# Local-attention layers: another order of the norm pieces, squares kept in the result's place, one lead-in stream with ScalarE copies

## The diff under test

Three things change in `stage_local`, for both layers and all cores. The look-back tiles and tile 0 form one stream (`lead`), in which a unit's projection goes ahead of the norm of the one before it and V comes among the last units; in this stream ScalarE, not VectorE, copies the projection to `raw`. The tiles beside attention (`beside`) have R, N and T in another order. The squares of K, and in the lead-in those of Q also, are written where the unit's result will stand, not in the single buffer `sqb`; Q's squares beside attention still use `sqb`. The scaling of the tables moves from the first R of a tile to its first T.

```diff
--- before.py
+++ after.py
@@ -1054,30 +1054,32 @@
         blocks = list(range(b0, b0 + nb))
         return [("V", p, tuple(blocks[i:i + 2])) for i in range(0, nb, 2)]
 
-    def first(p):
-
-        un = [(kq, j) for kq in (("k",) if p < 0 else ("k", "q")) for j in range(2)]
-        vb = values(p)
-        out = [("R", p) + un[0]]
-        for i in range(len(un)):
-            out.append(("R", p) + un[i + 1] if i + 1 < len(un) else vb.pop(0))
-            out.append(("N", p) + un[i])
-            if len(vb) > 1 and i == len(un) - 2:
+    def lead():
+
+        ps = list(range(-nh, 1))
+        un = [(p, kq, j) for p in ps for kq in (("k",) if p < 0 else ("k", "q")) for j in range(2)]
+        vb = [v for p in ps for v in values(p)]
+        out = [("R",) + un[0]]
+        for i, u in enumerate(un):
+            if i + 1 < len(un):
+                out.append(("R",) + un[i + 1])
+            else:
                 out.append(vb.pop(0))
-            out.append(("T", p) + un[i])
-        return out
+            out.append(("N",) + u)
+            if i >= len(un) - len(vb) - 1 and vb[1:]:
+                out.append(vb.pop(0))
+            out.append(("T",) + u)
+        return out + vb
 
     def beside(p):
 
         k0, k1, q0, q1 = ("k", 0), ("k", 1), ("q", 0), ("q", 1)
         v0, v1 = (values(p) + [None])[:2]
-        return [("R", p) + k0, ("N", p) + k0, ("R", p) + k1, ("T", p) + k0, ("N", p) + k1,
-                ("R", p) + q0, ("T", p) + k1, ("N", p) + q0, ("R", p) + q1, ("T", p) + q0,
-                v0, ("N", p) + q1, v1, ("T", p) + q1]
-
-    ev = []
-    for p in range(-nh, 1):
-        ev += first(p)
+        return [("R", p) + k0, ("R", p) + k1, ("N", p) + k0, ("T", p) + k0, ("R", p) + q0,
+                ("N", p) + k1, ("T", p) + k1, v0, ("N", p) + q0, ("R", p) + q1, ("T", p) + q0,
+                v1, ("N", p) + q1, ("T", p) + q1]
+
+    ev = lead()
     groups = [tile_groups(R, l, t) for t in range(NLQ)]
     units = [(t, hp, g) for t in range(NLQ) for hp in range(4) for g in groups[t]]
     begin = [units.index((t, 0, groups[t][0])) for t in range(NLQ)] + [len(units)]
@@ -1148,6 +1150,7 @@
     NKR = 13 if -(-R.T[l] // 128) == 13 else 12
     u_done = B.sem(f"lo{l}_unit")
     rawd = B.sem(f"lo{l}_raw")
+    rawl = B.sem(f"lo{l}_raw_lead")
     sqd = B.sem(f"lo{l}_sq")
     lnn = B.sem(f"lo{l}_norm_ln")
     rsd = B.sem(f"lo{l}_norm_rs")
@@ -1180,7 +1183,12 @@
             PLACE[ev] = len(BYPLACE)
             BYPLACE.append(ev)
 
-    NEV = [ev for ev in EV if ev[0] == "N"]
+    def in_place(p, kq):
+
+        return kq == "k" or p <= 0
+
+    NSQB = [ev for ev in EV if ev[0] == "N" and not in_place(ev[1], ev[2])]
+    NLEAD = sum(1 for ev in EV if ev[0] == "R" and ev[1] <= 0)
 
     def blocks(p):
         return HALO_BLOCKS[p] if p < 0 else LB[p][:2]
@@ -1219,6 +1227,22 @@
             s = PLACE[ev] % 3
             return B.ps[:, 2 * s:2 * s + 2, 0:w]
 
+        def result(p, kq, j, w):
+            if kq == "q":
+                return Qr[:, 2 * j:2 * j + 2, 0:w]
+            m0 = blocks(p)[0] % NKR
+            return Kr[:, 2 * j:2 * j + 2, m0 * 128:m0 * 128 + w]
+
+        def squares(p, kq, j, w):
+            return result(p, kq, j, w) if in_place(p, kq) else sqb[:, :, 0:w]
+
+        def wait_raw(eng, k):
+
+            if k < NLEAD:
+                eng.wait_ge(rawl, k + 1)
+            else:
+                eng.wait_ge(rawd, k + 1 - NLEAD)
+
         def release(eng, ev):
 
             i = PLACE[ev]
@@ -1227,7 +1251,7 @@
             old = BYPLACE[i - 3]
             k = NUM[old] + 1
             if old[0] == "R":
-                eng.wait_ge(rawd, k)
+                wait_raw(eng, k - 1)
             elif old[0] == "N":
                 eng.wait_ge(lnn, k)
             elif old[0] == "T":
@@ -1290,14 +1314,14 @@
                         r0, w = tile(p)
                         pe.wait_ge(sqd, k + 1)
                         for i in range(2):
-                            mm = pe.matmul(B.bank(s2 + i)[:, 0:w], B.hs2, sqb[:, i, 0:w],
+                            mm = pe.matmul(B.bank(s2 + i)[:, 0:w], B.hs2, squares(p, kq, j, w)[:, i, :],
                                            start=True, stop=True)
                         mm.then_inc(u_done, 1)
                     elif ev[0] == "T":
                         p, kq, j = ev[1:]
                         r0, w = tile(p)
                         o = l * 256 + (0 if kq == "k" else 128)
-                        pe.wait_ge(rawd, k + 1)
+                        wait_raw(pe, k)
                         for i in range(2):
                             mm = pe.matmul(B.bank(s2 + i)[:, 0:w], B.P2s[:, o:o + 128],
                                            raw[k % 2][:, i, 0:w], start=True, stop=True)
@@ -1362,7 +1386,13 @@
             def _(a):
                 for ev in EV:
                     k = NUM[ev]
-                    if ev[0] == "N":
+                    if ev[0] == "R" and k < NLEAD:
+                        r0, w = tile(ev[1])
+                        a.wait_ge(u_done, PLACE[ev] + 1)
+                        if k >= 2:
+                            a.wait_ge(outd, k - 1)
+                        a.copy(out=raw[k % 2][:, :, 0:w], in_=pset(ev, w)).then_inc(rawl, 1)
+                    elif ev[0] == "N":
                         p, kq, j = ev[1:]
                         r0, w = tile(p)
                         a.wait_ge(u_done, PLACE[ev] + 1)
@@ -1397,40 +1427,34 @@
 
             @block.vector
             def _(v):
-                seen = -NH - 1
                 v.memset(Vr[:, :, :, 64:128], 1.0).then_inc(one_d, 1)
                 for ev in EV:
                     k = NUM[ev]
                     if ev[0] == "R":
                         p, kq, j = ev[1:]
                         r0, w = tile(p)
-                        if p != seen:
-                            seen = p
+                        if k >= NLEAD:
+                            v.wait_ge(u_done, PLACE[ev] + 1)
+                            v.wait_ge(outd, k - 1)
+                            v.tensor_copy(out=raw[k % 2][:, :, 0:w], in_=pset(ev, w)).then_inc(rawd, 1)
+                        wait_raw(v, k)
+                        if ("N", p, kq, j) in NSQB[1:]:
+                            v.wait_ge(u_done, PLACE[NSQB[NSQB.index(("N", p, kq, j)) - 1]] + 1)
+                        v.tensor_mul(out=squares(p, kq, j, w), in0=raw[k % 2][:, :, 0:w],
+                                     in1=raw[k % 2][:, :, 0:w]).then_inc(sqd, 1)
+                    elif ev[0] == "T":
+                        p, kq, j = ev[1:]
+                        r0, w = tile(p)
+                        ct = tab[:, 0:1, 0:w] if kq == "k" else tab[:, 2:3, 0:w]
+                        st = tab[:, 1:2, 0:w] if kq == "k" else tab[:, 3:4, 0:w]
+                        dst = result(p, kq, j, w)
+                        if (kq, j) == ("k", 0):
                             wt = tile(p)[1]
                             v.wait_ge(tab_ld, 16 * (p + NH + 1))
                             v.tensor_scalar_mul(out=tab[:, 0, 0:wt], in0=tab[:, 0, 0:wt],
                                                 scalar1=B.pcol(l, PV_KS)).then_inc(tab_q, 1)
                             v.tensor_scalar_mul(out=tab[:, 2, 0:wt], in0=tab[:, 2, 0:wt],
                                                 scalar1=B.pcol(l, PV_QS)).then_inc(tab_q, 1)
-                        v.wait_ge(u_done, PLACE[ev] + 1)
-                        if k >= 2:
-                            v.wait_ge(outd, k - 1)
-                        v.tensor_copy(out=raw[k % 2][:, :, 0:w], in_=pset(ev, w)).then_inc(rawd, 1)
-                        v.wait_ge(rawd, k + 1)
-                        if k > 0:
-                            v.wait_ge(u_done, PLACE[NEV[k - 1]] + 1)
-                        v.tensor_mul(out=sqb[:, :, 0:w], in0=raw[k % 2][:, :, 0:w],
-                                     in1=raw[k % 2][:, :, 0:w]).then_inc(sqd, 1)
-                    elif ev[0] == "T":
-                        p, kq, j = ev[1:]
-                        r0, w = tile(p)
-                        ct = tab[:, 0:1, 0:w] if kq == "k" else tab[:, 2:3, 0:w]
-                        st = tab[:, 1:2, 0:w] if kq == "k" else tab[:, 3:4, 0:w]
-                        if kq == "k":
-                            m0 = blocks(p)[0] % NKR
-                            dst = Kr[:, 2 * j:2 * j + 2, m0 * 128:m0 * 128 + w]
-                        else:
-                            dst = Qr[:, 2 * j:2 * j + 2, 0:w]
                         v.wait_ge(u_done, PLACE[ev] + 1)
                         v.wait_ge(tab_q, 2 * (p + NH + 1))
                         if k > 0:
```

## What the kernel has to compute

```python
def _layer(x, wqkv, qs, ksc, wo, lg, lb, w1, b1, w2, b2):
    h = shift_token(x)
    q, k, v = jnp.split(h @ wqkv, 3, axis=-1)
    q, k, v = (to_heads(q), to_heads(k), to_heads(v))
    q = l2norm(q) * qs                    # t / clip(norm(t), 1e-12)
    k = l2norm(k) * ksc
    q, k = rotary_xpos(q, k)              # q*cos*scale + rotate_half(q)*sin*scale
    o = local_attention(q, k, v)          # (i < j) | (i > j + WINDOW) masked
    x = x + o.transpose(0, 2, 1, 3).reshape(b, n, INNER) @ wo
    ...
```

## Baseline

| | |
|---|---|
| median of 3 timed runs | 3035.21 us (3032.09 to 3279.03) |
| the profiled execution's own time | 3042.61 us |
| span of its slowest core (core 3) | 3041.0 us |
| spans of the even cores | 2988.3 to 2993.6 us |
| spans of the odd cores | 3029.4 to 3041.0 us |
| TensorE matmul busy, core 3 | 2638.7 us (87%) |
| VectorE busy | 1306.0 us (43%) |
| ScalarE busy | 1586.5 us (52%) |

### Its profile

The page is one execution under the profiler, slowest core; times in us unless marked ns, Lnnn a source line. Parts: engine busy times, 40 slices in busy tenths (PEclk is TensorE's granted clock), DMA queues, the critical chain, the costliest instruction groups (busy, mean ns, idle before and its releaser), DMA issues. The chain is left out here.

```text
span 3041.0 us, 46901 instructions; the slowest of 8 cores (2988.3 to 3041.0 us)
## 1 busy us (share of the span) xinstructions
PE 2638.7 (87%) x14658; PEld 1192.2 (39%) x14658; DVE 1306.0 (43%) x2333; ACT 1586.5 (52%) x2206; POOL 285.9 (9%) x446
## 2 busy tenths in 40 slices
PE   5989999989999999935577777999998777799996
PEld 2433333333333333311333344555554334455552
DVE  1223332323223222117656656544435665565436
ACT  0167668877789989906255557211111455621124
POOL 2000100010010000013100021001100000200200
PEclk9999999999999999965888888999999988799997
DMA  7143524144143132057300014222221000433402
GB/s 115 23 75 56 106 40 100 32 72 94 26 72 64 20 69 53 9 103 231 76 6 6 8 15 70 32 32 42 35 42 21 12 9 3 84 88 60 77 1 84
DMA packets 119702, 164.57 MB, mean 54 GB/s; under 512 B 11374, under 2 KB 85168, under 8 KB 119332
## 3 DMA queue, kind: packets, MB, share of 16 engines
q0 software_dynamic: 67904, 93.11, 20.5%
q1 hardware_dynamic: 51556, 68.36, 7.5%
HBM read 229.02 MB, written 28.24 MB: 85 GB/s over the span
## 5 line engine op out<-in xcount | busy, mean ns | idle before, releaser
L812 ACT ACTIVATE LA_ex<-psAll 128x768 bf16<-128x768 f32 (+3 forms) x1128 | 932.6, 855 | 205.7 <-PE psAll L728 128.9
L1779 ACT ACTIVATE LF_gl<-psAll,pvc 128x412 bf16<-128x412 f32 (+2 forms) x198 | 118.0, 596 | 597.2 <-PE psAll L1696 597.0
L728 PE MATMUL psAll<-LA_Q,LA_K 64*128 64x384 bf16 (+3 forms) x2256 | 393.7, 345 | 17.6 <-ACT LA_ex L812 9.9
L747 PE MATMUL psAll<-LA_ex,LA_V 128*65 128x384 bf16 (+3 forms) x1128 | 388.3, 344 | 0.1
L751 PE MATMUL psAll<-LA_ex,LA_V 128*128 128x384 bf16 (+3 forms) x1128 | 381.9, 339 | 0.3 <-DVE LA_nb L831 0.2
L1914 DVE SCALAR_TENSOR_TENSOR LF_h<-psAll,pvc,LF_gl 128x412 bf16<-128x412 f32 (+2 forms) x198 | 126.0, 636 | 433.0 <-ACT LF_gl L1779 422.1
L728 PEld LDWEIGHTS psAll<-LA_Q,LA_K 64*128 64x128 bf16 x2256 | 110.3, 93 | 402.2 <-issue 398.3
L1382 ACT ACTIVATE LL_ex<-psAll,bias_l 128x768 bf16<-128x768 f32 (+8 forms) x220 | 171.1, 801 | 121.4 <-PE psAll L1320 116.6
L842 DVE RECIPROCAL LA_rd<-LA_rd 128x384 f32<-128x384 f32 (+2 forms) x48 | 136.1, 2834 | 203.6 <-DMA LA_rd<-denspill 203.5
L1284 PE MATMUL psAll<-LXB,LWA 128*128 128x384 bf16 (+3 forms) x832 | 148.5, 343 | 57.7 <-PEq L921 25.4
L1886 DVE TENSOR_TENSOR LX<-LX,psAll 128x412 f32<-128x412 f32 (+2 forms) x360 | 187.2, 564 | 7.2 <-PE psAll L1675 7.1
(11 more groups left out here) (176 smaller groups left out, 3222.5 us busy)
## 6 DMA issues: line engine op xcount, KB each, us to landing
LWA<-w POOLq DMA_DIRECT2D x54, 256.0 KB, 8.5
LA_W<-wqc POOLq DMA_DIRECT2D x48, 256.0 KB, 4.0
LA_W<-woc POOLq DMA_DIRECT2D x48, 256.0 KB, 4.5
LA_W<-wkc POOLq DMA_DIRECT2D x40, 256.0 KB, 4.4
LF_WB<-w POOLq DMA_DIRECT2D x36, 256.0 KB, 15.3
LL_r<-rspill SPq DMA_DIRECT2D x16, 412.0 KB, 5.2
x0spill<-LX SPq DMA_DIRECT2D x4, 1648.0 KB, 9.3
LF_x_sq<-x0spill SPq DMA_DIRECT2D x32, 193.5 KB, 3.4
```

The source lines that it names most:

```text
L728: mm = pe.matmul(B.bank(2 * (n % 2) + side)[:, lo:w], K[64 * side:64 * side + 64, hp, kb * 128:(kb + 1) * 128], Q[64 * side:64 * side + 64 ...
L747: pe.matmul(AV[0][0:65, lo:w], V4[:, kb, hp, 0:65], ex[n % NEX][:, 0, lo:w], start=(kb == 0), stop=last)
L812: a.activation(out=ex[n % NEX][:, :, lo:w], in_=B.ps[:, 2 * (n % 2):2 * (n % 2) + 2, lo:w], func=AF.Exp, scale=0.125).then_inc(exp_d, 1)
```

## Expected

The odd cores set the end (slowest 3041.0 us), with in-order TensorE idle for short VectorE and ScalarE chains. Gains of 5 + 9.6 + 7.7 = 22 us, taken as 16, gave 3019 us, range 3000 to 3036 us.

## Measured

New time over old: 0.9715, so faster.

The changed kernel takes 2950.82 us (median of 4 runs, 2948.34 to 3240.67) against 3038.7 us for the kernel before, measured beside it (median of 4, 3032.09 to 3279.03). In some executions of every kernel here the cores of a die run at a lower granted clock and the time is some per cent longer (3240.67 us here, 3279.03 us before), and the ratios and profiles leave these out. The ratio is 0.9715, with a 95% interval of 0.9687 to 0.9744: 2.85% faster. The predicted time was 3019 us, with a range of 3000 to 3036 us, so the gain (88 us by the medians) is more than five times the one forecast.

The account below looks back on a forecast made before the run.

Parts of the forecast that it names:

- 22 us were summed up and cut to 16: Both local layers: gains of 5, 9.6 and 7.7 us, cut because TensorE queues behind VectorE's other work too.
- Of these 28.8 us I take half as removed, and a third of that as given back: Beside attention: TensorE's waits of 18.2 us for squares and 10.6 us for Ln shrink, saving 9.6 and 7.7 us by layer.
- Giving the copies to ScalarE does not break that beat: Lead-in: copy, square and rotation stay in a row at 5.0 us; the single stream saves 2.5 us per layer.
- The way to the slower side: Beside attention: VectorE waits earlier, delaying masks and result copies 1 us per unit over 36 units, ending near 3071 us.

## Looking back

### Why the prediction was wrong

The direction was right, the size was not: 22 us were summed up and cut to 16, the range was 3000 to 3036 us, and the kernel took 2950.82 us. The mean span of the four odd cores, which set the end, fell by 91.4 us (one profiled execution of each kernel).

The main cause of the measured outcome is the new order of projection, sum of squares and rotation beside attention. With it alone the kernel took 2992.46 us, against 3037.80 to 3049.03 us for the kernel before beside it (ratio 0.983), and the parts beside attention became 39.4 us shorter over both layers, of the 68.3 us of the whole change; the idle time ahead of the sums of squares of layer 0 on core 3 fell from 24.2 to 4.5 us. TensorE now seldom reaches a sum of squares before VectorE has copied and squared. No piece carries the whole: moving the table scaling from the first projection to the first rotation is worth 14.8 us alone (3008.93 us for the kernel) and 17.5 us within the whole change, the squares in the result's place 6.0 us, and together with the order they make some 63 of the 68.3 us beside attention.

The gain of the odd cores, term by term, in us over both layers:

| term | forecast | measured |
|---|---|---|
| idle time of TensorE beside attention | 17.3 | 38.4 |
| the same matmuls in less time, at a higher clock | none | 29.8 |
| lead-ins | 5 | 9.8 |
| before the first local layer | none | 12.6 |

Point by point:

- **The step that failed most is one that was not in the sum: the clock.** The forecast valued a microsecond of idle time at one microsecond. Before the change the granted clock beside attention was 0.85 on core 3 in layer 0, and within 4 us behind each of seven stops of 3.75 to 6.37 us it was 0.50. After the change it was 0.94, the longest stop was 2.73 us, and the same matmuls beside attention took 29.8 us less over both layers. With 20 useless matmuls put into the stop ahead of each tile's first sum of squares, and nothing else changed, those parts took 16.8 us less (502.7 against 519.5 us). So work in the stops gives back clock. Shortening the long stops is not always enough: with the table scaling moved alone the longest stop on core 3 was 2.73 us too, but the clock of layer 1 stayed at 0.86. Which of the shorter stops hold it down was not tested.
- **"Of these 28.8 us I take half as removed, and a third of that as given back" (9.6 us in layer 0, 7.7 in layer 1).** The 28.8 us were TensorE's waits for the square on VectorE and for the norm's Ln. This term was mis-sized: TensorE's idle time beside attention fell by 22.6 and 15.9 us. On core 3 in layer 0 both waits went entirely, not by half (20.2 and 10.6 us over the whole part). The order alone took 20.9 us of idle time over both layers, near the forecast 17.3 but not by its terms, which is in part luck: both waits went there too, and the idle time ahead of the value sums grew from 17.9 to 32.8 us in layer 0. The rest came from the two pieces for which the sum had no term. Without the moved table scaling the changed kernel has 11.3 us more idle time, and without the squares in the result's place 6.2 us more.
- **The wait for the rotation tables was not seen.** The forecast put all of TensorE's wait for the square down to the order. The timeline shows VectorE standing 3.95 us for a table transfer inside one such wait, and moving the scaling alone took the wait for squares from 20.2 to 10.1 us in layer 0 of core 3. The move of the scaling stands in the diff as a change of its own, and the forecast did not price it.
- **The cores were taken one at a time.** 12.6 us came to the odd cores ahead of their first local layer. With only the even cores changed, the kernel took 3026.48 us (ratio 0.9952) and the odd cores began at 1451.0 us instead of 1465.3. Before, an even core's weight loads fell into the end of its neighbour's attention.
- **The lead-in: "Giving the copies to ScalarE does not break that beat", 5 us in all.** The chain was read rightly. After the change ScalarE's copy still waits for the result two units back, and the square 0.99 us for the copy. The size was half of the measured one: the two lead-ins gained 9.8 us, and the move of the table scaling alone gave 5.7 (98.8 to 93.1 us). How the other 4.1 divide between the single stream, ScalarE's copies and the squares was not measured one by one; the lead-ins with the squares back in one buffer took 89.8 us, 0.8 more. A kernel with VectorE's copies in the new stream was not run.
- **The way to the slower side** (VectorE held up, masks and result copies late by 1 us a unit) showed in part. On core 3 in layer 0 the value sums' wait for masks fell from 9.7 to 6.9 us, but their wait for VectorE's result copies grew from 6.3 to 15.5 us. The gains were far larger.

The range of 3000 to 3036 us was drawn around a sum that held neither the clock nor the table nor the neighbours, and it could not hold them.

### What to carry to other kernels

Price a stop of TensorE by what the granted clock does behind it as well as by its length; where the windows show 0.50 behind stops, the second part can be nearly as large as the first (29.8 us beside 38.4 here). It need not come back at once: with the table scaling moved alone no stop on core 3 was over 2.73 us, and the clock of layer 1 stayed at 0.86. When a row names the instruction that ended a wait, look one step further, at what that instruction's engine itself waited for: the square was late in part because VectorE had to wait for a table transfer first (the wait for it fell from 20.2 to 10.1 us when that was moved). Where cores run at different phases, ask also what a faster core's transfers will now collide with, or stop colliding with, on its neighbour.

### What the runs showed of the hardware

- A pause of TensorE of 6.37 us, with the clock at 1.00 before it, left the granted clock at 0.50 for the following work for some 5 us; with 3.42 us of matmuls in that pause and 0.56 us of it left, it stayed at 1.00.
- More work can take less time: 180 matmuls more on core 3, 30.8 us of busy time, and 16.8 us less in the stages that hold them (mean of the odd cores).
- The clock can stay low without long stops: with none over 2.73 us on core 3 the granted clock of a part of 220 us was 0.86, as it was with three stops of 3.75 to 4.14 us in it.
- Cores whose program was not changed began a later stage 14.3 us earlier (1465.3 to 1451.0 us) when their neighbours' program was faster and their weight loads came 60 us sooner.
